# Attention loop of a transformer layer: the pipeline written out, and one cast moved from VectorE to GpSimd

## The edit

All 38 steps are written out, with constant semaphore counts, and no loop is left. The cast of group 3 to its high half moves from VectorE to GpSimd, which does it just ahead of that group's subtraction. For the last four items VectorE still does the subtraction of group 3, and waits for GpSimd's cast.

```diff
--- before.py
+++ after.py
@@ -250,17 +250,13 @@
 
         def pipeline(eng, step, between=None):
 
-            for c in range(STORE):
+            for n in range(STEPS + STORE):
                 if between:
-                    between(c)
-                step((0, c))
-            with eng.Fori(1, PAIRS - 1) as k:
-                for c in range(STORE - B, STORE):
-                    step((k, c))
-            for c in range(STORE - B, STORE + B):
-                if between:
-                    between(B * (PAIRS - 1) + c)
-                step((PAIRS - 1, c))
+                    between(n)
+                k, c = n // B, n % B
+                while c < STORE - B and k > 0 or k >= PAIRS:
+                    k, c = k - 1, c + B
+                step((k, c))
 
         def on_act(m):
             return m % 2 == 1 and m < UNITS - 6
@@ -435,6 +431,11 @@
                 g.tensor_tensor(lo[:, 1:PAIRS, :], wraw[i][:, 1:PAIRS, :], hi[:, 1:PAIRS, :],
                                 ALU.subtract).then_inc(wrl_done, 1)
 
+            def high(n, u):
+
+                pool.wait_ge(exp_done, count(n, 5, u + 1))
+                g.tensor_copy(Ph[:, n[1] % 2, u, :], P32[:, (5 * n[1] + u) % 4, :]).then_inc(phd_done, 1)
+
             def low(n, u):
 
                 if live(n) and not (shared(n) and u in PL_DVE):
@@ -446,6 +447,8 @@
 
             def step(s):
                 m, n = minus(s, EXP), minus(s, EXP + 1)
+                if live(n):
+                    high(n, 3)
                 low(n, 3)
                 low(n, 4)
                 for u in range(3):
@@ -842,12 +845,6 @@
                                            mask[:, S - n:S], -1.0 / SC, 3e38, ALU.add, ALU.min,
                                            mneg[:, r, QT * h + i:QT * h + i + 1]).then_inc(max_done, 1)
 
-            def high(m, u):
-                dve.wait_ge(exp_done, count(m, 5, u + 1))
-                if u == min(set(range(5)) - set(PH_ACT)):
-                    wait(dve, av_mm, count(m, 2, -2))
-                v.tensor_copy(Ph[:, m[1] % 2, u, :], P32[:, (5 * m[1] + u) % 4, :]).then_inc(phd_done, 1)
-
             def halves_low(s, i):
                 hi, lo = ((2, 3), (1, 0))[i]
                 r = s[1] % 2
@@ -880,11 +877,9 @@
                                         o_b[h][:, 0:QT * VW].rearrange("p (t c) -> p t c", t=QT)[:, :, 0:DH],
                                         rec[:, QT * h:QT * h + QT].unsqueeze(2).broadcast_to([P, QT, DH]),
                                         ALU.mult).then_inc(norm_done, 1)
-                if live(n):
-                    high(n, 3)
-                    if shared(n):
-                        dve.wait_ge(phd_done, count(n, 1, 1))
-                        low(n, 3)
+                if live(n) and shared(n):
+                    dve.wait_ge(phd_done, count(n, 1, 1))
+                    low(n, 3)
                 fill(s)
                 if live(s) and s[1] % B == 0:
```

## The program it belongs to

```python
def attn(x, Q_w, Q_b, K_w, K_b, V_w, V_b, O_w, O_b):
    q = einsum('bpm,hmd->bphd', x, Q_w) + Q_b        # k and v likewise
    logits = einsum('bqhd,bkhd->bhqk', q, k) / sqrt(64)
    logits = where(causal, -100000.0, logits)
    attn = einsum('bhqk,bkhd->bqhd', softmax(logits), v)
    return einsum('bqhd,hdm->bqm', attn, O_w) + O_b

def ffn(x, router_w, up_proj, down_proj):
    probs = softmax(einsum('nh,eh->ne', xt, router_w))
    scores, idx = top_k(probs, 2)                    # renormalised into gate
    h = einsum('nh,ehd->end', xt, up_proj)
    hidden = silu(h[..., :128]) * h[..., 128:]
    return einsum('ne,enh->nh', gate, einsum('end,edh->enh', hidden, down_proj))

x = x + attn(layernorm(x), ...)
x = x + ffn(layernorm(x), ...)
```

## Where the time went without the edit

| | before |
|---|---|
| median of 3 runs | 389.1 us (387.0 to 390.27) |
| the profiled execution's own time | 389.23 us |
| its span in the trace | 387.4 us |
| granted TensorE clock, mean | 0.981 |
| TensorE (PE) busy | 359.9 us, 93% |
| VectorE (DVE) busy | 333.0 us, 86% |
| ScalarE (ACT) busy | 310.2 us, 80% |
| GpSimd (POOL) busy | 247.2 us, 64% |
| from 200 to 260 us: PE, DVE, ACT, POOL busy | 59.58, 57.25, 53.87, 42.68 us |

### Its profile

The page is one execution under the profiler, slowest core; times in us unless marked ns, Lnnn a source line. Parts: engine busy times, 40 slices in busy tenths (PEclk is TensorE's granted clock), DMA queues, the critical chain, the costliest instruction groups (busy, mean ns, idle before and its releaser), DMA issues. The chain is left out here.

```text
span 387.4 us, 14465 instructions
## 1 busy us (share of the span) xinstructions
PE 359.9 (93%) x4926; PEld 269.6 (70%) x4926; DVE 333.0 (86%) x1241; ACT 310.2 (80%) x622; POOL 247.2 (64%) x222
## 2 busy tenths in 40 slices
PE   5466899999999999999999999999889999999994
PEld 2132477777778777777777877788779985566663
DVE  5857789999999999999999999999998669678567
ACT  2556899888899889988889988998993638878882
POOL 5005477677677766767767777677483227779893
PEclk9967899999999999999999999999999999999999
DMA  8997455434553345533454334553300000000010
GB/s 194 216 238 178 117 110 119 91 84 95 118 109 85 81 96 118 112 81 81 101 119 106 81 81 102 119 109 83 117 3 3 2 3 0 3 28 8 22 30 28
DMA packets 43634, 33.64 MB, mean 87 GB/s; under 512 B 10160, under 2 KB 43088, under 8 KB 43600
## 3 DMA queue, kind: packets, MB, share of 16 engines
q1 hardware_dynamic: 43600, 33.19, 39.2%
HBM read 5.85 MB, written 1.05 MB: 18 GB/s over the span
## 5 line engine op out<-in xcount | busy, mean ns | idle before, releaser
L444 POOL TENSOR_TENSOR arena<-arena 128x512 f16<-128x512 f32 x152 | 179.4, 1189 | 77.7 <-ACT arena L578 67.5
L1043 PE MATMUL bank<-arena 128*128 128x128 f16 (+3 forms) x528 | 118.8, 260 | 9.2 <-DVE arena L857 5.3
L841 DVE CUSTOM_DVE_ANT_0 arena<-bank,arena 128x128 bf16<-128x128 f32 (+3 forms) x256 | 117.4, 487 | 4.5 <-issue 4.2
L1044 PE MATMUL bank<-arena 128*128 128x128 f16 (+3 forms) x528 | 119.6, 259 | 0.0
L1045 PE MATMUL bank<-arena 128*128 128x128 f16 (+3 forms) x528 | 118.0, 259 | 0.0
L571 ACT ACTIVATE arena<-bank 128x512 f32<-128x512 f32 x160 | 95.3, 596 | 16.9 <-PE bank L1140 16.0
L578 ACT ACTIVATE arena<-arena 128x512 f16<-128x512 f32 x128 | 81.4, 636 | 0.0
L1136 PE MATMUL bank<-arena 128*128 128x128 f16 (+3 forms) x256 | 76.4, 301 | 0.6 <-ACT arena L571 0.6
L1043 PEld LDWEIGHTS bank<-arena 128*128 128x128 f16 x528 | 51.7, 98 | 24.3 <-DVE arena L857 7.7
L1153 PE MATMUL bank<-arena 128*128 128x128 f16 (+3 forms) x256 | 61.8, 304 | 6.1 <-DVE arena L841 3.9
L1167 PE MATMUL bank<-arena 128*128 128x65 f16 x640 | 64.5, 195 | 1.1 <-issue 1.1
(11 more groups left out here) (105 smaller groups left out, 655.9 us busy)
## 6 DMA issues: line engine op xcount, KB each, us to landing
arena<-arena SPq DMA_DIRECT2D x64, 192.0 KB, 2.8
arena<-arena SPq DMA_DIRECT2D x64, 128.0 KB, 2.4
arena<-arena SPq DMA_DIRECT2D x64, 64.0 KB, 2.4
arena<-in_L_attn_x_dram SPq DMA_DIRECT2D x4, 256.0 KB, 3.9
arena<-arena SPq DMA_DIRECT2D x4, 256.0 KB, 6.6
arena<-in_L_ffn_up_proj_dram SPq DMA_DIRECT2D x2, 512.0 KB, 4.5
out_dram<-arena SPq DMA_DIRECT2D x8, 128.0 KB, 1.9
arena<-in_L_attn_Q_w_dram SPq DMA_DIRECT2D x1, 512.0 KB, 5.2
```

The source lines that it names most:

```text
L444: g.tensor_tensor(Pl[:, n[1] % 2, u, :], P32[:, (5 * n[1] + u) % 4, :], Ph[:, n[1] % 2, u, :], ALU.subtract).then_inc(pl_done, 1)
L841: v.tensor_tensor_reduce(junk[:, idx % 2, first:first + n], sn_b[idx % 2][:, first:first + n], mask[:, S - n:S], -1.0 / SC, 3e38, ALU.add, ...
L1043: pe.matmul(dst, ah, bh, start=first, stop=False)
L1044: pe.matmul(dst, ah, bl, start=False, stop=False)
```

## Expected

The prediction took TensorE to bound the changed stretch. It summed -0.8 - 1.3 - 0.5 + 0.5 us and some tenths for line 893 to about -2 us of 389.1, predicting 387.3 us, range 384 to 391.5.

## Timing with the edit

The kernel needs nearly the same time, 0.36% less.

| | before | after |
|---|---|---|
| median of 20 runs each | 388.64 us (386.88 to 390.27) | 387.17 us (385.36 to 389.0) |
| ratio, 95% interval | | 0.9964 (0.9948 to 0.998) |
| the profiled execution's own time | 389.23 us | 386.75 us |
| its span in the trace | 387.4 us | 385.0 us |
| TensorE, VectorE, ScalarE, GpSimd busy | 359.9, 333.0, 310.2, 247.2 us | 360.2, 320.5, 308.8, 265.0 us |

The change makes the kernel 0.36% faster, some 1.4 us; the interval allows 0.8 to 2.0. Single runs of either kernel scatter by 3.4 to 3.6 us, so the trace, in which the same steps can be laid side by side, is the finer measure.

The account below looks back on a forecast made before the run.

Parts of the forecast that it names:

- TensorE bounds the stretch: Between 70 and 265 us TensorE was said to idle only 1.3 us among the shown groups, everything else running beside it.
- The return of the cast: VectorE's relief returns TensorE's 1.3 us wait at line 857 and part of ScalarE's 4.3 us at line 893.
- The loop, 0.13 us a turn: Writing out the loop's six turns was to save about 0.13 us each, some 0.8 us.
- Show no stall: Steps that are written out were said to run no faster than those in the loop and to show no stall.
- The two side terms: Perhaps 0.5 us gained in the first, VectorE-bound steps; 0.5 us charged for VectorE's waits in the last four items.
- GpSimd's cast, 0.6 to 1.15 us: Estimated time of the added cast in each step, said to fit GpSimd's idle 2.2 us a step.
- The slower way: GpSimd's cast over 1.2 us, group 4's low half late, TensorE waiting 0.2 us in 32 steps: 395 us.
- The sum: All terms for the whole kernel together: about -2 us of 389.1, giving 387.3 us.

## Review

### Why the prediction was nearly right

**The main cause.** The gain comes from one wait in every fourth step, in which VectorE writes the bias columns of a new pair of heads. There VectorE's normalisation, its cast, the bias write with a wait for itself and a row maximum stood in order ahead of the first low half of the projections, for which TensorE's V projection waits; the step took 8.30 us and the others 7.93. In all six such steps TensorE's V projection started 0.40 us after the matmul ahead of it, and nowhere else in the 24 steps from step 7 to step 31 were two starts more than 0.22 us apart. With the cast moved to GpSimd and the loop kept, no such gap was left, that step took 7.97 us, the 24 steps 2.0 of the 2.5 us less that both parts save, and the kernel 386.99 us against 388.84, ratio 0.9958 (0.9938 to 0.9978). By the times the change with both parts, 0.9964 (0.9948 to 0.998), can't be told from it.

**TensorE bounds the stretch: right.** VectorE lost 20 us of casts over 32 items, and TensorE got about 2 us of them. In steps without the bias write VectorE's time ahead of the first low half was slack: after the change it waits there for ScalarE, 0.52 us a step (12.4 us in 24). With only the order of bias and cast exchanged on VectorE, its load the same, the long step fell by 0.09 us, and with the cast gone by 0.33. With VectorE's cast kept but put behind the low half, the V projection's gap fell from 0.40 to 0.07 us: the cast's place ahead of the low half is the cost, whichever side of the bias it is on. No kernel that kept the cast on VectorE was as short as the change, though: in that one TensorE waited for the second low half in every step, and it took 394.39 us.

**The return of the cast, 1.3 us for TensorE's wait for the low halves and some tenths for ScalarE's wait for the bias columns: right in kind, too small.** The listed idle time of TensorE was taken for the whole wait. By the steps' starts the long step lost 8.30 - 7.93 = 0.37 us, 2.2 us in six, of which the cast's move alone returned 2.0 us. The list counts only the time after the modelled end of the last matmul (0.21 us in one such step), not the time from its start to the next one's, 0.40 us where 0.03 is usual.

**The loop, 0.13 us a turn and 0.8 us in all: right for the turn, not for the rest.** The turn costs 0.10 us (8.01 against 7.91). But the loop also lengthened the long step: written out with VectorE's cast kept, that step fell to 8.16 us and the stretch by 1.6 us. The two gains don't add: 1.6 and 2.0 us alone, 2.5 together, since both shorten the same wait (by 0.14 and 0.33 us in each long step, by 0.34 together) and one step of the change was 0.35 us late. In the measured time writing out alone gave 0.9983 (0.9965 to 1.0). What in the loop costs this time was not separated.

**"Show no stall": wrong, by little.** The written-out steps of before had none, those of the change have one of 0.35 us. Single DMA issues that copy the halves (lines 354 to 356) also took over 1 us, late in the pipeline, three or four in each of the three written-out kernels and none in the four with the loop. (The issue made once in a step took over 1 us once, at 267 to 277 us, in all seven.) Timeline of the queue, after (an issue of line 355 and its neighbours):

```profile
253.25 0.62 SPq L354 DMA_DIRECT2D arena<-arena  x1
253.91 1.94 SPq L355 DMA_DIRECT2D arena<-arena  x1
255.89 0.60 SPq L356 DMA_DIRECT2D arena<-arena  x1
```

Up to step 31 none of them delayed TensorE in the change; in the kernel with only the loop written out TensorE waited 0.33 us for a DMA once, behind step 31. What makes an issue slow was not tried.

**The two side terms, -0.5 us at the start and +0.5 us in the last four items: both came to nothing.** The start took 62.74 and 62.77 us, and what follows step 31 took 131.73 and 131.77 us, although VectorE waited for GpSimd's cast in each of the last four items, 1.6 us in all. In these profiles the start follows the clock more than the cast. From 15 to 45 us TensorE was at 1.2 GHz for part of the time and at 2.4 GHz for the rest; the mean granted clock there was 0.77 before and 0.72 after. With VectorE's cast and the loop kept and only the order of bias and cast exchanged it was 0.72 too, and the start took 62.69 us; with the cast moved alone it was 0.89, and the start took 60.44 us. The two terms were of equal size and opposite sign, so the sum did not suffer.

**GpSimd's cast, 0.6 to 1.15 us: right,** 613 ns, and its idle time of 55.5 us took it. The slower way, a cast over 1.2 us that makes the low half of group 4 late, did not come.

**The sum: close by luck.** The terms, -0.8, -1.3, -0.5 and +0.5 us and some tenths, add up to about -2.4 us; they were put as "about -2 us", and 387.3 us is only 1.8 us below 389.1, the median of 3 runs, for which 20 runs gave 388.64. The undersized wait, the loop's share of it and the terms that were nothing nearly balanced: the traces differ by 2.4 us too. But the medians differ by 1.5, with an interval from 0.8 to 2.0 us, and that 387.17 lies so near to 387.3 is owed to the rounding and the base, not to the steps.

Two things in the runs lie between 2.4 and 1.5 us. In 7 of the change's 20 runs the time was 2.5 to 2.9 us above the span of the trace, in its other 13 and in every run of a kernel with the loop 1.7 to 1.9 us. Also, the change's runs had a lower mean granted clock, a median of 0.978 against 0.984 in the runs of the kernel before beside the experiments; in every kernel the runs with a lower clock tend to be the longer ones. At a like clock, 0.982 to 0.986, the medians were 388.45 us before (22 runs), 387.15 with the cast moved alone (5 runs) and 386.25 with both parts (8 runs), in the order of the traces. Why the change's runs differ in these two things was not tried.

### What to carry to other kernels

Lay the steps of a pipeline side by side by the starts of one instruction of the engine that bounds it: a step that is long once in four showed 0.37 us where the list of idle times showed 0.2. Count what an engine does in order ahead of the result that the bounding engine waits for, not its load: moving a cast of 0.42 us behind that result only carried the wait to the next one and cost 1.4%, while in its old place it filled a gap in three steps of four. Two parts of a change that shorten the same wait don't add up. Before two kernels some tenths of a per cent apart are compared by their medians, compare the granted clocks of their runs.

### What the runs showed of the hardware

In these traces VectorE's write of the bias columns waits out a running instruction of GpSimd. The write, 128x2, takes 0.15 us while GpSimd stands idle (12 of 12 writes, before and with only the loop written out) and 0.39 us after the change, where it ends 0.02 us after GpSimd's running subtraction (in the step shown it began at 134.48 us and ended at 134.87; GpSimd's two subtractions ended at 132.57 + 2.28 = 134.85):

```profile
132.57 2.28 POOL L445 TENSOR_TENSOR arena<-arena 128x512 f16<-128x512 f32 x2 [0.36 <-ACT arena L581]
134.79 0.61 POOL L437 CAST arena<-arena 128x512 f16<-128x512 f32 x1
```

In the five kernels in which the write begins during a subtraction, all 30 writes, of 0.35 to 0.47 us, end 0.02 to 0.03 us after the subtraction.

The cast itself took 635 ns on average before the change, where each began during a subtraction and ended 0.28 to 0.33 us after it, and 418 ns in the kernel that did it behind the first low half, while GpSimd was idle (groups by form, 70 to 265 us):

```profile
L849 DVE CAST arena<-arena 128x512 f16<-128x512 f32 x24 | 10.0, 418 | 0.0
```

The Trainium skill, page "SBUF — State Buffer", section "Who interferes with whom", says that casts and tensor-scalar operations of VectorE can, in its two-port modes, take the port pair shared with GpSimd, that whoever issues first holds it for a whole instruction, and that the other is blocked rather than slowed. The trace agrees with blocking: the write of 0.15 us ended with GpSimd's instruction. For a plan this means that the cast's price on VectorE was 0.42 us of work and on average 0.2 us of waiting for GpSimd (0.31 us in most steps with a bias write, in which the cast took 0.73 us).

A wait of VectorE for its own bias write cost 0.19 to 0.24 us of idle time in all 24 cases in the loop, where the count comes from a register, and 0.04 us in all 18 cases written out with a constant (with only the loop written out, 0.15 us from 134.76, the next instruction at 134.96).
